# A decoder layer on one core: cross-attention two slots later, background work spread out, places on VectorE, projection biases on TensorE

## The diff under test

- `LAG` is 12, so steps 0 to 11 are self-attention alone, 12 to 51 alternate, 52 to 63 are cross-attention alone. There are still 64 steps.
- `plan()` puts a group's items on more steps, earlier before their use, mostly on turns 1 and 3; parking and spreading are separate jobs; a group's scatter takes four steps of two transfers (two of four in the last groups).
- The input ring has four groups (`XB`), the ring of self-attention rows 14. The copies `xc` and `x1c` (row plus bias, on POOL) are gone. The bias enters the projection instead: its product with ones of three bf16 parts that add up to the bias, on PE behind the projection, in the same accumulation.
- `place` is on DVE for every group, with the gate weights; POOL keeps the running counts (`count`) and the scatters. The old DVE `place_last` for the last group is gone.
- In the start DVE makes the three bias parts and does the statistics and norm of group 2 ahead of the first maxima; POOL's larger clearings move into steps 1 to 3.

```diff
-LAG = 10
+LAG = 12
...
-        asked = max(turned + 1, free)
-        keys = asked if g >= 2 else turned - 2
-        put(turned, 2, "x2t", g)
-        put(asked, 0, "q2", g)
-        put(keys, 2, "k2", g)
-        put(keys + 1, 2, "v2", g)
-        job(asked, "rows_q2", g)
-        job(keys, "rows_k2", g)
+        asked, keys = min(own + 6, need - 3), min(own + 10, need - 3) if g else 3
+        values = min(own + 11, need - 1) if g else 5
+        put(own + 4, 1, "x2t", g)
+        put(asked, 1, "q2", g)
+        put(keys, 2 if keys == asked else 1, "k2", g)
+        put(values, 1, "v2", g)
+        job(asked, "park_q2", g)
+        job(keys, "park_k2", g)
+        job(max(asked, free), "spread_q2", g)
+        job(max(keys, free), "spread_k2", g)
...
-                mm(PROJ, onormt[:, :], w, start=True, stop=True).then_inc(s_proj, 1)
+                mm(PROJ, onormt[:, :], w, start=True, stop=False)
+                mm(PROJ, three_ones[0:96, :], c3[0:96, int(st.cross), :], start=False, stop=True).then_inc(s_proj, 1)
...
                 if st.cross:
-                    dve.wait_ge(s_x1c, st.seq + 1)
-                    more = x1c[:, st.seq % RING, :]
+                    dve.wait_ge(s_res, SELF_STEP[st.seq] + 1)
+                    more = x1[:, st.seq % RING, :]
                 else:
-                    dve.wait_ge(s_xfree, st.group + 1)
-                    if st.seq >= X1S:
-                        dve.wait_ge(s_x1c, st.seq - X1S + 1)
-                    more = xc[:, st.group % 2, st.i, :]
+                    more = xin[:, st.group % XB, st.i, :]
...
+                own = pay[:, g % 2, :, :, :]
+                dve.wait_ge(s_gexp, g + 1)
+                did(V.tensor_scalar(gden[:, :], gexp[:, :], 1.0, None, ALU.add))
+                did(V.reciprocal(own[:, :, 0, D], gden[:, :]))
...
+                if g:
+                    dve.wait_ge(s_scat, scat_count(g - 1))
+                V.tensor_copy(dest[:, :, :], destf[:, :, :]).then_inc(s_pay, 1)
...
+            statistics(2)
+            normed_group(2)
...
+            def count(g):
```

More of the change, by code:

```diff
@@ L49 @@
 YROWS = TOPK * NTOK
-LAG = 10
+LAG = 12
 AHEAD = 2
-RING = 12
+RING = 14
+XB = 4
 SLOTS = SEQS + LAG
@@ new lines, in plan @@
+            put(xnt, 1 if g >= 4 else 0, "xnt", g)
+            for k, names in enumerate((("q", "rq"), ("k", "rk"))):
+                put(made + k, 1, names[0], g)
+                put(made + k, 3, names[1], g)
+                job(made + k, "sum", (g, k))
+                job(made + k + 1, "high", (g, k))
+                job(made + k + 2, "low", (g, k))
+                job(made + k + 2, ("park_q", "park_k")[k], g)
+            job(max(free, made + 3), "spread", g)
+            put(free + 3 if g >= 4 else free + 1, 3, "v", g)
@@ L143, in plan @@
-        job(last + NORM, "keep", g)
+            put(last + 3, 0, "x3t", g)
+            put(last + 3, 2, "log", g)
+            chosen = last + 4
+        elif g >= NG - 4:
+            put(last + 3, 2, "x3t", g)
+            put(last + 4, 0, "log", g)
+            chosen = last + 5
+        else:
+            put(last + 4, 1, "x3t", g)
+            put(last + 5, 3, "log", g)
+            chosen = last + 6
         if chosen < NS:
             job(chosen, "mark", g)
[L146 to L149, removed]
+            put(chosen, 3, "pos", g)
+            job(chosen, "count", g)
+            for i in range(GS):
+                job(chosen + 1 + i // 2 if g >= NG - 4 else chosen + 2 + i, "scatter", (g, i))
@@ L349, in decoder_layer @@
         s_set2 = sem("s_set2")
-        s_x = [sem(f"s_xin{i}") for i in range(2)]
+        s_x = [sem(f"s_xin{i}") for i in range(XB)]
         s_ctx = sem("s_ctx")
@@ new lines, in count, with scatter @@
+                for k in range(2):
+                    pool.wait_ge(s_counted, 3 * g + k + 1)
+                    G.tensor_tensor(seen[:, :], seen[:, :], gsum[:, k, :], ALU.add).then_inc(s_counted, 1)
+                pool.wait_ge(s_counted, 3 * g + 3)
+                G.tensor_copy(seenb[:, :], seen[:, :]).then_inc(s_seen, 1)
+            def scatter(g, i):
+                pool.wait_ge(s_pay, g + 1)
+                pool.wait_ge(s_rowid, 2 * g + 2)
+                pool.wait_ge(s_copy, g + 1)
+                for k in range(TOPK):
+                    pool.indirect_dma_start(
+                        out=routed, out_offset=bass.IndirectOffsetOnAxis(ap=dest[:, i, k:k + 1].bitcast(U32), axis=0),
+                        in_=pay[:, g % 2, i, k, :], in_offset=None, bounds_check=SPARE - 1, oob_is_err=False).then_inc(s_scat, 16)
@@ L1531, in step @@
                     norm_instance(near(st, -NORM))
-                for g in jobs_at(n, "halved"):
-                    low_part(g, 1)
-                for g in jobs_at(n, "add_bias"):
-                    add_bias(g)
-                for g in jobs_at(n, "turned"):
-                    turned(g, 0)
-                    low_part(g, 0)
-                    turned(g, 1)
-                for g in jobs_at(n, "place"):
-                    place_tokens(g)
-                for g in jobs_at(n, "scatter"):
-                    scatter(g, (0, 1) if g not in begun else (2, 3))
-                    begun.add(g)
+                for g, k in jobs_at(n, "low"):
+                    low_part(g, k)
+                for g, i in jobs_at(n, "scatter"):
+                    scatter(g, i)
+                if n in (1, 2):
+                    set_up_values(n - 1)
+                if n == 3:
+                    set_up_later()
+                for g, k in jobs_at(n, "sum"):
+                    turned(g, k)
+                for g in jobs_at(n, "count"):
+                    count(g)
                 if n >= LATE:
```

227 lines of the change are left out of this document (96 added, 131 removed).

## The program it belongs to

```python
x = x + self_attn(layernorm(x))          # 16 heads of 8, rotary positions, softmax, output bias bp
x = x + cross_attn(layernorm(x), ctx)    # 77 context rows, 16 heads of 8, softmax, output bias bo
x = x + moe(layernorm(x))                # 8 experts, top 2 by gate, 128 -> 512 -> 128, then its own norm
```

## The kernel as it stood

| | |
|---|---|
| median of 3 runs | 767.65 us (765.35 to 769.48) |
| the profiled execution | 766.81 us, span of its instructions 764.9 us |
| busy share of the span | PE 78%, PEld 56%, DVE 51%, POOL 49%, ACT 43% |
| mean granted TensorE clock | 0.837 of full speed |

### Profiler output for the unedited kernel

How to read it: one execution, slowest core, us unless ns; L and a number is a source line. 1 busy time by engine, 2 the same in 40 slices (tenths; PEclk the granted TensorE clock), 3 DMA queues, 4 the chain that set the end, 5 groups by cost and what they waited for, 6 DMA issues and landing times.

```text
span 764.9 us, 22117 instructions
## 1 busy us (share of the span) xinstructions
PE 599.2 (78%) x7629; PEld 427.7 (56%) x7631; DVE 390.5 (51%) x1292; ACT 332.6 (43%) x867; POOL 376.0 (49%) x554
## 2 busy tenths in 40 slices
PE   3569789989789698788788587992099988888782
PEld 1236555655456455555555355661099877877630
DVE  3368567676366446535545433321555444444465
ACT  1125556665355445435436342330055444444333
POOL 4444454635744643762552550737665444444455
PEclk9779999999679859859859885555589999999987
DMA  3340433314614202302003021001222211111182
GB/s 94 112 127 16 117 104 112 98 52 116 205 41 133 81 16 76 102 26 84 12 26 88 18 65 31 27 18 45 62 59 65 59 53 51 52 53 51 32 243 82
DMA packets 74424, 55.60 MB, mean 73 GB/s; under 512 B 9025, under 2 KB 70982, under 8 KB 74339
## 3 DMA queue, kind: packets, MB, share of 16 engines
q1 hardware_dynamic: 69954, 45.92, 21.2%
q0 software_dynamic: 4384, 8.53, 3.1%
HBM read 33.62 MB, written 19.23 MB: 69 GB/s over the span
## 4 chain that ended last, share of the span: by engine, by line
PE 52%; DVE 16%; issue 9%; another core or an unknown queue 6%; POOL 5%; DVEq 3%; DMA 3%; ACT 2%; SPq 2%; POOLq 0%; ACTq 0%
PE AV L716 7%; PE S L893 6%; PE AV L905 6%; DVE nmp L1112 6%; PE ST L691 4%; PE AV L810 4%; PE W L761 4%; PE ST L697 3%; PE SM L743 3%; DVEq L1344 3%; PE SM L733 2%; POOL routed L1522 2%; PE SM L905 2%; PE SM L738 1%
## 5 line engine op out<-in xcount | busy, mean ns | idle before, releaser
L1112 DVE TENSOR_REDUCE nmp<-S 128x4 bf16<-128x512 f32 (+1 forms) x256 | 142.7, 578 | 148.2 <-PE S L659 96.3
L941 ACT ACTIVATE prob<-ST 128x512 f32<-128x512 f32 (+1 forms) x256 | 138.4, 593 | 91.4 <-PE ST L697 70.4
L1063 ACT ACTIVATE va<-S,b1s 128x128 f32<-128x128 f32 x288 | 82.2, 368 | 98.8 <-PE S L893 93.8
L1589 POOL DMA_INDIRECT expert_out<-va,prob x72 | 70.7, 982 | 92.1 <-DVE va L1371 72.9
L691 PE MATMUL ST<-nmt,onesr 32*77 32x128 bf16 (+1 forms) x1024 | 87.1, 243 | 18.0 <-DVE nmp L1112 7.2
L716 PE MATMUL AV<-prob,va 77*32 77x128 f32 (+1 forms) x2048 | 98.3, 318 | 0.0
L893 PE MATMUL S<-va 128*128 128x128 f32 x576 | 81.7, 286 | 15.7 <-DVE va L1359 15.4
L893 PEld LDWEIGHTS S<-va 128*128 128x128 f32 x576 | 71.6, 195 | 23.6 <-DVE va L1359 23.5
L1461 POOL TENSOR_SCALAR ve<-mv 128x1 f32<-128x1 f32 x64 | 15.1, 236 | 138.5 <-DVE mv L1149 137.3
L691 PEld LDWEIGHTS ST<-nmt,onesr 32*77 32x77 bf16 (+1 forms) x1024 | 59.7, 116 | 41.9 <-issue 34.4
L1522 POOL DMA_INDIRECT routed<-pay,dest x64 | 64.4, 1006 | 24.0 <-issue 17.1
(11 more groups left out here) (193 smaller groups left out, 1200.1 us busy)
## 6 DMA issues: line engine op xcount, KB each, us to landing
prob<-routed SPq DMA_DIRECT2D x72, 65.0 KB, 1.8
qs<-q_parts SPq DMA_DIRECT2D x32, 128.0 KB, 2.7
ks<-k_parts SPq DMA_DIRECT2D x32, 128.0 KB, 2.7
q2s<-q_parts SPq DMA_DIRECT2D x32, 128.0 KB, 2.7
va<-expert_out SPq DMA_DIRECT2D x16, 256.0 KB, 3.6
k2s<-k_parts SPq DMA_DIRECT2D x32, 77.0 KB, 2.3
xin<-x SPq DMA_DIRECT2D x8, 256.0 KB, 3.1
q_parts<-rpart SPq DMA_DIRECT2D x8, 256.0 KB, 2.2
```

The costliest lines, as they stand in the source:

```text
L941: act.activation(prob[0:st.keys, j, :], ST[j % 2][0:st.keys, :], ACT.Exp, scale=SCALE).then_inc(s_exp, 1)
L1063: last = act.activation(ht[:, k, q, :], S[k][:, q * P:(q + 1) * P], ACT.Gelu, bias=b1s[:, bass.ds(b + q, 1)])
L1112: V.tensor_reduce(nmp[:, st.at % 2, row_tile(p), 0:NB], S[p % 2][:, 0:NB * st.keys].rearrange("p (b k) -> p b k", b=NB), AX.X, ALU.max, ne ...
L1589: pool.indirect_dma_start(out=expert_out, out_offset=bass.IndirectOffsetOnAxis(ap=xr[:, c % ROUND, D + 1:D + 2].bitcast(U32), axis=0), in_ ...
```

## Expected

It took PE's waits, chiefly for POOL's late norms, and the half clock behind them as the bound. From 766.8 us, -5 -45.9 -20 +8.3 +6.1 +2.8 -2.0 = -55.7 gave 711 us, range 690 to 742.

## On the chip

Faster: a run takes 3.1% less time than it did.

The changed kernel takes 743.19 us (median of 4 runs, 740.86 to 747.67) against 767.34 us for the kernel before beside it: a ratio of 0.969, 95% interval 0.964 to 0.975. It is faster, by 24 us where the prediction had 56, and 1 us above the range of 690 to 742. The profiled execution has a span of 740.5 us.

A forecast was written before the change was run, and what follows sets the result against it.

The forecast's parts named there:

- the middle's 45.9 us: Steps 23 to 53: 230.8 us would become 184.9 with no stalls and full clock; all 45.9 us counted as gain.
- the end's 32.3: Steps 54 to 63: 90.3 us would become 58.0 with no stalls and full clock; 20 us counted as gain.
- the low stretches: Four stretches in the middle steps at clock 0.61, 26.0 us each, alternating with 34.2 us at full clock.
- The common measure: PE's rate in steps 11 to 22 at full clock, 61.0 ns an instruction, applied to all steps: 87.3 us to gain.
- Removed waits: In the steps, items spread earlier and POOL's copies dropped, so PE's waits for x2t, residuals and spread rows go: -5 -45.9 -20.
- The first stretch: Steps ahead of step 23: 73.8 us against 64.7 at full clock; 5 of the 9.1 us counted as gain.
- Places on DVE: Places moved from POOL to DVE, 1.18 us each, seven groups within the steps, each delaying PE in full: +8.3 us.
- The bias product: 64 extra PE products behind the projection, one weight load of 0.096 us each: +6.1 us, bounds nothing and 20.8.
- Start and tail: First maxima 2.8 us later from DVE's added work ahead of them; last norms some 2 us earlier: +2.8 and -2.0.
- the middle keeps half its low stretches: Rival: DVE's places and norms delay PE enough to bring two of four low stretches back: 734 us, chance 0.25.
- Slower: Rival: the place waiting in DVE's queue brings half clock into every group, bias products cost in full: 792 us, chance 0.05.

The follow-up runs named there:

- the timed run: Changed kernel with scatters of groups 0 to 3 issued singly over more steps, each held until the step's first exponential is done: 715.72 us, ratio 0.941.
- the run without biases: Changed kernel without the 48 indirect DMAs within the steps and without the bias product: 711.36 and 694.03 us in 2 runs.

## Afterwards

### Why the prediction was wrong

**The step that failed** is the sentence "I count the middle's 45.9 us in full", with 20 of the end's 32.3 behind it. It took the low stretches of the earlier trace rows for the work of POOL's places and norms, because the wait of the earlier trace rows stands in the first of them. The same stretch holds eight scatters, which I had counted only as POOL's time; that DVE then stood 7.67 us for "remote" was not looked at. Leaving the scatters out takes 39.7 us off the steps of the kernel before (467.2 to 427.5) and 47.6 off those of the changed one (438.3 to 390.7; 37.0 with POOL kept as busy). The change left this standing. Whether it added the 8 us between the two is not shown, as the two executions of the changed kernel without scatters differ by 10.9.

**The common measure was right.** Without scatters steps 23 to 53 take 183.4 us, where 61.0 ns a record gave 184.9 and the edits' costs came on top. Between the two kernels without scatters the middle gives 16.7 us and the end 20.3, the 20 that the prediction counted, although not by its reasons alone: without scatters the first x3t item did not bring the clock down (a wait of 1.25 us in step 58), the second did (1.31 us in step 62). With POOL busy the first did, as predicted, and the clock stayed at half. In the changed kernel itself x3t waits only 0.54 us within the steps, in step 62; the clock falls in step 58, behind pairs that are 1.63 and 1.48 us late in steps 57 and 58. So the fall in the end was forecast, but not by its cause.

**Removed waits.** Right as to place: x2t for POOL and the late k2s are gone. The first stretch gave 0.5 and not 5: steps 1 to 11 are 5.7 us shorter, but step 0 takes 8.7 us, at clock 0.58, where it took 5.1, and steps 12 to 22 are 1.7 longer.

**Places on DVE**, +8.3: six groups are placed within the steps, and not seven. Without scatters PE waits for the residual in each step that has a place, 1.0 to 1.1 us in four of the six and 0.7 in two, 5.8 in all; some steps without a place have 0.4 to 1.1 there as well. Right in kind, a little large.

**The bias product**, +6.1: about 1 us. Product and load are as long as the earlier trace rows let expect; here are they, as duration in ns min/median/max:

```profile
L766 PEld LDWEIGHTS SM<-c,three_ones x64: 100/100/152, 65.3 to 494.0; 96*128 96x128 bf16 x64
L766 PE MATMUL SM<-c,three_ones x64: 221/221/314, 65.4 to 494.2; 96*128 96x128 bf16 x64
```

But much of it falls into time that PE waits anyway: ahead of the turned maxima in step 24 it waits 0.76 us for the residual with the product and 0.81 without. The lower bound, nothing, was the nearer one. The estimate from the Trainium skill's page "TensorE: Matmul & The Clock Gate", section "Back-to-back issue gap", 5.2 us, is too high for the same reason.

**Start and tail**: +2.8 and -1.8, against +2.8 and -2.0. In the start this is in part luck. The seven small instructions took 3.4 us and not 2.0, the bias row ended 0.7 us earlier than before, and the allowance for gaps took up the rest.

**The rivals.** The nearest was "the middle keeps half its low stretches", 734 us, and its sign of it (a swinging clock with DVE as releaser) is what the waits show. Its cause, DVE's places and norms, is not: with DVE's items moved the time is the same, and with the scatters gone the waits for onorm fall from 21.4 us to 11.2, none of them over 1.02. Slower did not come, since the place stops nothing for long.

**What stays open.** By what way an indirect DMA's issue holds PE's signals is not seen, nor why it holds those of the score products and lets others pass. Nor is it settled when a stall brings the clock down: the timed run falls to half clock in steps 41 and 42, and the run without biases in steps 33 and 34, with no late pair there, while the run without scatters stays at full clock in all four but for part of step 34.

### What to carry over

When a consumer starts late though its producer's last instruction has ended and it stood free, look at what a third engine does in that moment, and at releasers that name no instruction, before calling either of the two the bound. A low stretch with a wait in it has not been explained by that wait until its other contents are taken out one by one. Indirect scatters beside a tightly coupled PE are better issued one at a time, held back to a point of the step where none of the products ends that the exponentials wait for, than in rows of two or four: 0.941 of the kernel before against 0.969 here.

### What was not expected of the hardware

While POOL issues indirect DMAs in this kernel, ACT and DVE learn late of PE's score products: 1.34 us for two DMAs of 1.08 and 0.98 us, 3.4 us for four in a row. PE's own stream goes on, and DVE's signals reach PE: in the changed kernel seven onorm end within a scatter, and PE's next product follows each by at most 0.06 us. Not every signal of PE is held either. Of the 12 pairs in the changed kernel whose last product ends within a scatter 10 are late; of the 26 turned maxima that do so in the timed run none is. POOL's compute instructions of the same length and POOL's ordinary DMAs of the same bytes have no such effect. In this kernel 48 such DMAs, 49 us of POOL's time, cost 37 to 48 us of a loop in which POOL is not the bound.
